# One GCN-and-LSTM kernel on one core: other banks and a later own product for the column gather, kept sums in halves, output stored in pairs

## The chip, the cores and the metric

The kernel runs on one core of a Trainium2 chip. The metric is the device time of one execution in microseconds; the median of the runs is compared. Three runs of the kernel before took 875.7, 876.4 and 877.35 us.

## The reference

Two graph layers and one LSTM run over the same 1250 rows of 512 numbers, each added to its input.

```python
def gcn2(h, h0, src, dst, norm, w1, w2, b, layer):      # beta = log(1/layer + 1), ALPHA = 0.1
    agg = segment_sum((h * norm)[src], dst) * norm
    f, f0 = agg * (1 - ALPHA), h0 * ALPHA
    return relu((1 - beta) * f + beta * (f @ w1) + (1 - beta) * f0 + beta * (f0 @ w2) + b)

h = layernorm(x) @ fc_w.T + fc_b
x = x + gcn2(gcn2(h, h, ..., layer=1), h, ..., layer=2)
u = layernorm(x)
for t in range(1250):                       # the rows are the time steps of the LSTM
    f, i, o = sigmoid([u[t], hid] @ W_f|W_i|W_o + b);  g = tanh([u[t], hid] @ W_c + b_c)
    cell = f * cell + i * g;  hid = o * tanh(cell);  hs[t] = hid
out = x + hs
```

There are 20000 edges; every array is float32.

## The kernel before, in words

N = 1250 rows stand in T = 10 tiles of R = 125; D = 512 columns are K = 4 chunks of P = 128. PSUM has 8 banks of 512 float32. A planner in the host code (`put`, lines 352 to 386) gives each product a bank and its turn there. PE waits with `wait_bank` until the product that had the bank before was emptied, and tells with `fill`; the reader tells with `empty`. Every engine works its own list strictly in order, and semaphores join the lists.

**The first layer.** The edges are turned into a dense count matrix, `y1 = h0 @ w11` is made tile by tile and emptied by DVE (`whole_rows`, L1201), scaled by a power of two and split into two float16 parts: the first by ACT (`first_parts`, L992), the second by DVE (`second_parts`, L1221). DVE's list then runs: second parts of tiles 0 to 4, the three degree banks (L1341), second parts 5 to 9, h0T scaled (L1346, `h0_scaled`), the diagonal added to w21 (L1229, `folded21`), three reciprocals, ten subtractions for the low counts, the diagonal of w12, and then the twelve results of the column gather (L1361). The column gather (`gather_columns`) goes over four chunks f of columns. For each it waits for its three banks, adds 10 tiles x 2 parts x 3 blocks of 512, 512 and 226 rows (L784), and right after it 4 x 3 products of float32 h0T with w21 (L791, "own columns"), whose last one fills the bank. The planner before deals banks 0 to 7 in turn: f = 0 has banks 0, 1, 2. Ahead of it bank 0 held the third degree product, bank 1 the row sizes, banks 2 to 5 the tiles 6 to 9 of y1, and banks 6 and 7 the other two degree products.

**The LSTM** is solved by nine sweeps over the whole sequence. A sweep has U = 16 units: chunk j of four, window i % 4 of 313 or 312 rows. For a unit PE sums four gates into four banks, DVE adds what the input gives (L1478 or L1465), ACT does sigmoid and tanh, POOL multiplies (L612), DVE runs the recurrence as a scan (L1492), ACT does tanh of the cell, POOL forms the hidden state (L616, L623, L632), and DVE forms the next operand (L1510, L1502). Sweep 5 is the freezing sweep: for each unit i `first_products(i)` makes 32 matmuls (4 gates x 2 weight parts x 4 chunks, L885) whose sum is kept, and `second_products(i)` makes 4j matmuls with j = i // 4 (L898). Units 0 to 3 alternate between banks 0 to 3 and 4 to 7; from unit 4 on the first products always use banks 0 to 3 and the second products banks 4 to 7. PE's order is first(i + 1), second(i). `first_kept_in` on DVE adds all four banks to z in one instruction (L1449), and before it has done so PE may not start the next first products:

```python
else:
    pe.wait_ge(first_kept, i - Q)                       # PE, first_products(i), i > 4
...
dve.wait_ge(first_summed, i - Q + 1)                    # DVE, first_kept_in(i)
nc.vector.scalar_tensor_tensor(out=z, in0=ps[:, 0:4, 0:w], ...).then_inc(first_kept, 1)
```

**The end.** PE turns the hidden state back into rows (`tile_to_rows`, four transposes a tile, L651) in banks 0 to 7, 0, 1, after a wait for both last units of the last sweep. DVE adds xr to each tile (`out_add`, L1441), reduces two convergence measures (L1521 to L1525), PE turns these, DVE makes a flag (L1528, L1530), and every engine but POOL reads the flag into a register and branches; the branch, a step-by-step LSTM for inputs on which the sweeps don't converge, isn't taken here. SP stores each tile as two DMAs (112 and 13 rows), waits for all 20, waits for the flag, reads it and branches.

Of the kernel before, what the change touches and what calls it, by code (L numbers as in the profile page):

```python
# [18 lines left out]
ALU = mybir.AluOpType  # L19
# [11 lines left out]
def gnn_lstm_kernel(nc, x, src, dst, fc_w, fc_b, w1_1, w2_1, b_1, w1_2, w2_2, b_2,  # L31
# [20 lines left out]
    with ExitStack() as ctx:  # L52
# [327 lines left out]
        LAST_STAGES += all_of("z", X_LATE) + [("x2T", T - 1)] + all_of("z", G * B)[X_LATE:]  # L380
        later = itertools.cycle(range(BANKS))
        for product in all_of("agg1", K * B) + all_of("y2", T) + [("size", 1)]:
# [107 lines left out]
        def is_laid(n):  # L490
            return laid_by_act(n) or laid_by_pe(n)

        def span_of(i):

            return i // Q, *WINS[i % Q]
# [4 lines left out]
        def _(sp):  # L500
# [47 lines left out]
            out_v = out.rearrange("(t p) d -> p t d", p=R)  # L548
            for t in range(T):
                wait_emptied(sp, "out", t)  # L550
                for a, b in ROWS_SPLIT:
                    sp.dma_start(out_v[a:b, t, :], out_rows[a:b, t, :]).then_inc(stored, 16)
            sp.wait_ge(stored, 16 * T * len(ROWS_SPLIT))
            sp.wait_ge(flag_ready, 1)
            with sp.If(sp.value_load(flag[0:1, 0:1], min_val=0, max_val=1) != 0):
                sp.dma_start(region(ROWS_AT, G * N), zx_kept).then_inc(zx_back, 16)
                for g, w in enumerate((W_f, W_i, W_o, W_c)):
                    sp.dma_start(wh[:, :, g, :], w[D:2 * D, :].rearrange("(k p) d -> p k d", p=P)).then_inc(wh_in, 16)
                for t in range(T):
                    wait_emptied(sp, "again", t)  # L560
                    sp.dma_start(out_v[:, t, :], xr[:, t, :]).then_inc(stored, 16)
                sp.wait_ge(stored, 16 * T * (len(ROWS_SPLIT) + 1))

# [74 lines left out]
        def _(pe):  # L638
# [134 lines left out]
            def gather_columns(parts, f, counted_):  # L773
# [3 lines left out]
                for s in range(T):  # L777
                    for m in range(parts):
# [4 lines left out]
                        for n, (a, w) in enumerate(NBLK):  # L783
                            nc.tensor.matmul(bank("agg1", f * B + n)[:, 0:w],  # L784
                                             row_parts[:, s, m // counted_, f * P:(f + 1) * P],
                                             adj[m % counted_][:, s, a:a + w], start=(s == 0 and m == 0), stop=False)
                pe.wait_ge(h0_scaled, K)
                pe.wait_ge(folded21, K)
# [30 lines left out]
            with pe.If(many != 0):  # L819
                pe.wait_ge(low_counts, T)  # L820
                for f in range(K):
                    gather_columns(4, f, 2)
            with pe.Else():
                for f in range(K):
                    gather_columns(2, f, 1)
            pe.wait_ge(folded12, K)
            for t in range(T):
# [41 lines left out]
            def first_products(i):  # L869

                n = KEEP * U + i
                j, a, w = span_of(i)
                half = 4 * (n % 2) if i < Q else 0
                if i <= Q:
                    pe.wait_ge(z_added, n + 1 - U)
                else:
                    pe.wait_ge(first_kept, i - Q)
                if is_laid(n - 2):
                    pe.wait_ge(unit_gated, 2 * n - 3)
                for late in range(2):  # L880
                    pe.wait_ge(oper_ready, min(KEEP * U, KEEP * U + i + 1 - Q * (2 - late)))
                    for q in range(4):
                        for part in range(2):
                            for k in range(K - 1, K) if late else range(K - 1):
                                mm = nc.tensor.matmul(ps[:, half + q, 0:w], w_part[part][:, k, q, j * P:(j + 1) * P],  # L885
                                                      oper[FIRST][:, k, a:a + w], start=(part == 0 and k == 0),
                                                      stop=(part == 1 and k == K - 1))
                mm.then_inc(unit_summed if i < Q else first_summed, 1)

# [59 lines left out]

            pe.wait_ge(z_added, LAST * U + 2)  # L950
            pe.wait_ge(unit_gated, 2 * len(SWEEPS) * U)
            for t in range(T):
                pe.wait_ge(hidden_ready, (LAST - KEEP) * U + Q * (K - 1) + 1
                           + sum((t + 1) * R > a for a, _ in WINS[1:]))
                tile_to_rows("out", t, hT)
            pe.wait_ge(worst_ready, 1)
            pe.wait_ge(weights_most, 2)
            nc.tensor.transpose(ps[0:1, 0, P:2 * P], worst[:, 2:3], ident[:, :])
            nc.tensor.transpose(ps[0:1, 0, 0:P], worst[:, 0:1], ident[:, :]).then_inc(worst_turned, 1)

# [15 lines left out]
        def _(act):  # L976
# [199 lines left out]

            all_sweeps(act, unit, (0, 1, -2, 2, 3), before_first=z_until)
            act.wait_ge(flag_ready, 1)
            with act.If(act.value_load(flag[0:1, 0:1], min_val=0, max_val=1) != 0):
# [8 lines left out]
        def _(dve):  # L1188
# [221 lines left out]
            def z_until(at):  # L1410

                for i in range(z_before(at - 1) + 1 if at % U else 1, z_before(at), 2):
# [13 lines left out]
                    elif i == G * B - 1:  # L1426
# [6 lines left out]

            OUT_EARLY = [range(0, WINS[0][1] // R),
                         range(WINS[0][1] // R, (WINS[2][0] + WINS[2][1]) // R)]

            def out_add(t):
# [6 lines left out]
            def first_kept_in(i):  # L1444

                j, a, w = span_of(i)
                z = z4[:, :, j, a:a + w]
                dve.wait_ge(first_summed, i - Q + 1)
                nc.vector.scalar_tensor_tensor(out=z, in0=ps[:, 0:4, 0:w], scalar=1.0 / WEIGHT_SCALE, in1=z,  # L1449
                                               op0=ALU.mult, op1=ALU.add).then_inc(first_kept, 1)  # L1450

            def unit(n, s, sw, i, k):
# [4 lines left out]
                if k == 0 and sw.keep and i >= Q:  # L1457
# [5 lines left out]
                    dve.wait_ge(unit_summed, n + 1 - U)  # L1463
                    dve.wait_ge(first_kept, i - Q + 1)
                    nc.vector.scalar_tensor_tensor(out=g, in0=ps[:, 4:8, 0:w], scalar=1.0 / (WEIGHT_SCALE * REST_SCALE),  # L1465
# [28 lines left out]
                if k == 2 and sw.less:  # L1494
                    if sw.to is None and i >= U - 2:
                        for t in OUT_EARLY[i - U + 2]:
                            out_add(t)
# [16 lines left out]
            all_sweeps(dve, unit, (0, 1, 2), {KEEP: lambda: dve.wait_ge(zx_saved, 16)}, z_until)  # L1514
            for t in range(OUT_EARLY[-1][-1] + 1, T):
                out_add(t)

            dve.wait_ge(oper_ready, len(SWEEPS) * U)
            dve.wait_ge(second_squared, 2 * K)
            for n in range(2):  # L1520
# [7 lines left out]
            nc.vector.tensor_scalar(far[:, :], ps[0:1, 0, 0:2 * P], 1.0, None, ALU.is_gt).then_inc(diff_step, 1)  # L1528
            dve.wait_ge(diff_step, 4)
# [47 lines left out]
```

## Time and profile before

| what | us |
|---|---|
| median of three runs | 876.4 |
| the profiled execution | 873.65 |
| its span | 871.9 |
| PE busy | 815.1 |
| DVE busy | 563.2 |
| ACT busy | 456.3 |
| POOL busy | 248.4 |

The span is the time between the first and the last instruction of the profile; the execution's own time is 1.75 us longer. A profile row gives start, duration, engine, line, operation, operands and, in brackets, the idle time of the engine before the row and what ended it. A float32 matmul of the program stands as two matmuls in the rows.

### The profile page before, as it was taken

The page shows a single profiled execution, that of the slowest core. Times are in us where ns is not written, and L with a number is a line of the kernel's source. Part 1 is how long each engine was busy: PE and PEld are TensorE (multiplying, and loading weights), DVE is VectorE, ACT ScalarE, POOL GpSimd, SP SyncE. Part 2 cuts the span into 40 slices and gives each one's busy share as a digit, 9 for nine tenths or more (in the row PEclk, how much of TensorE's full clock was granted, in tenths as well). Part 3 has the DMA queues.
Part 4 walks back from the last instruction along what each step waited for, and adds up shares of the span by engine and source line. Part 5 has one row for each costly group of instructions (what it writes and reads, how often), then busy time and mean ns, then how long its engine had stood idle before and what let it go on. Part 6 is the DMA issues. An engine that isn't in the chain of part 4 may idle for free.

```text
span 871.9 us, 13334 instructions
## 1 busy us (share of the span) xinstructions
PE 815.1 (93%) x4126; PEld 471.2 (54%) x4126; DVE 563.2 (65%) x1051; ACT 456.3 (52%) x938; POOL 248.4 (28%) x410
## 2 busy tenths in 40 slices
PE   4789999799999999999999999999998899999994
PEld 1344534355544444445545576666676566666673
DVE  5976766493012644523323189999984667999996
ACT  7733533411012300136565289999973234888893
POOL 3332310000000000002112066666652222666552
PEclk9899989999999999999999999999999999999997
DMA  9000001000000340111111087000000000000003
GB/s 283 36 1 1 0 1 61 2 1 1 1 0 0 106 136 25 36 36 37 48 48 37 0 353 236 2 1 2 2 1 1 2 1 1 1 1 1 2 2 118
DMA packets 18734, 35.37 MB, mean 41 GB/s; under 512 B 1428, under 2 KB 9808, under 8 KB 18291
## 3 DMA queue, kind: packets, MB, share of 16 engines
q1 hardware_dynamic: 18671, 34.55, 12.1%
q8 instruction: 38, 0.62, 0.3%
q14 instruction: 25, 0.20, 0.1%
HBM read 19.18 MB, written 15.36 MB: 40 GB/s over the span
## 4 chain that ended last, share of the span: by engine, by line
PE 88%; DVE 6%; ACT 3%; issue 2%; DMA 0%; SPq 0%; DVEq 0%; POOL 0%; POOLq 0%
PE ps L938 27%; PE ps L865 15%; PE ps L659 8%; PE ps L885 8%; PE ps L784 5%; PE ps L806 5%; PE ps L680 4%; PE ps L716 4%; PE ps L815 4%; PE ps L791 4%; DVE arena L1449 2%; DVE arena L1294 1%; PE ps L934 1%; DVE arena L1293 1%; ACT arena L1010 1%
## 5 line engine op out<-in xcount | busy, mean ns | idle before, releaser
L612 POOL TENSOR_TENSOR arena<-arena 128x313 f32<-128x313 f32 (+1 forms) x144 | 109.1, 758 | 511.6 <-ACT arena L1148 424.9
L938 PE MATMUL ps<-arena 128*128 128x313 f16 (+1 forms) x1792 | 248.8, 296 | 2.7 <-ACT ps L1167 1.8
L938 PEld LDWEIGHTS ps<-arena 128*128 128x128 f16 x1792 | 166.9, 97 | 84.3 <-ACT ps L1167 19.0
L1146 ACT ACTIVATE arena<-arena 128x939 f32<-128x939 f32 (+1 forms) x144 | 141.8, 985 | 94.1 <-DVE arena L1465 50.7
L1492 DVE TENSOR_TENSOR_SCAN arena<-arena 128x313 f32<-128x313 f32 (+1 forms) x144 | 149.3, 1037 | 7.4 <-POOL arena L612 7.1
L1478 DVE SCALAR_TENSOR_TENSOR arena<-ps,arena 128x936 f32<-128x936 f32 (+3 forms) x116 | 133.7, 1153 | 12.7 <-PE ps L885 7.8
L865 PE MATMUL ps<-arena 128*128 128x512 f32 (+1 forms) x384 | 134.6, 512 | 0.0
L865 PEld LDWEIGHTS ps<-arena 128*128 128x128 f32 x384 | 72.3, 189 | 61.3 <-issue 61.1
L1293 DVE TENSOR_SCALAR arena<-arena 125x500 bf16<-125x500 int16 x208 | 72.8, 350 | 26.9 <-PE ps L716 24.6
L885 PE MATMUL ps<-arena 128*128 128x313 f16 (+1 forms) x512 | 70.3, 296 | 7.6 <-DVE arena L1449 7.6
L659 PE MATMUL ps<-arena 128*125 128x512 f32 x160 | 72.2, 608 | 1.7 <-ACT arena L1028 1.3
L716 PE MATMUL ps<-arena 125*128 x208 | 58.9, 408 | 13.2 <-DVE arena L1294 9.3
L1171 ACT ACTIVATE arena<-arena 128x313 f32<-128x313 f32 (+1 forms) x144 | 66.2, 460 | 8.7 <-DVE arena L1492 5.1
L885 PEld LDWEIGHTS ps<-arena 128*128 128x128 f16 x512 | 48.6, 97 | 29.0 <-DVE arena L1449 11.1
L632 POOL TENSOR_TENSOR arena<-arena 128x313 f16<-128x313 f32 (+1 forms) x80 | 59.2, 740 | 8.3 <-DVE arena L1423 8.0
L1404 DVE TENSOR_SCALAR arena<-ps,bias 128x512 f32<-128x512 f32 (+1 forms) x24 | 15.5, 645 | 69.3 <-PE ps L865 69.3
L601 POOL TENSOR_TENSOR arena<-arena 125x4 f32 x104 | 35.2, 339 | 86.4 <-DVE arena L1294 60.5
L1294 DVE TENSOR_SCALAR arena<-arena 125x128 bf16<-125x128 int16 x208 | 52.8, 254 | 0.0
L659 PEld LDWEIGHTS ps<-arena 128*125 128x125 f32 x160 | 30.1, 192 | 39.2 <-issue 37.5
L784 PE MATMUL ps<-arena 125*128 125x512 f16 (+1 forms) x240 | 44.7, 347 | 6.3 <-DVE arena L1341 6.3
L806 PE MATMUL ps<-arena 125*128 125x512 f16 x200 | 44.8, 379 | 0.0
L1128 ACT ACTIVATE arena<-ps 128x312 f32<-128x312 f32 (+1 forms) x108 | 44.6, 413 | 0.3
(181 smaller groups left out, 834.7 us busy)
## 6 DMA issues: line engine op xcount, KB each, us to landing
zx_kept<-arena SPq DMA_DIRECT2D x1, 10000.0 KB, 27.2
arena<-in_L_gnn_w SPq DMA_DIRECT2D x4, 1024.0 KB, 12.2
arena<-in_x SPq DMA_DIRECT2D x5, 448.0 KB
x_kept<-arena SPq DMA_DIRECT2D x10, 224.0 KB
arena<-x_kept SPq DMA_DIRECT2D x1, 2240.0 KB
out<-arena SPq DMA_DIRECT2D x10, 224.0 KB
arena<-in_L_ffn_W_f SPq DMA_DIRECT2D x8, 256.0 KB, 2.8
arena<-in_L_ffn_W_i SPq DMA_DIRECT2D x8, 256.0 KB, 3.0
```

What stands on the lines that cost most here:

```text
L612: nc.gpsimd.tensor_tensor(g[:, 1, :], g[:, 1, :], g[:, 3, :], ALU.mult).then_inc(ig_ready, 1)
L659: mm = nc.tensor.matmul(bank(stage, t)[0:R, :], cols[:, k, t * R:(t + 1) * R], w[:, k, :], start=(k == 0), stop=(k == K - 1))
L716: mm = nc.tensor.matmul(bank("adj", n)[:, 0:KEY], slot[:, KEY:HOT], slot[:, 0:KEY], start=False, stop=False, skip_group_check=True)
L784: nc.tensor.matmul(bank("agg1", f * B + n)[:, 0:w], row_parts[:, s, m // counted_, f * P:(f + 1) * P], adj[m % counted_][:, s, a:a + w], s ...
L806: mm = nc.tensor.matmul(bank("agg2", t), adj_flat[:, at:at + P], row_parts[:, s, m // counted_, :], start=(s == 0 and m == 0), stop=(s == ...
L865: mm = nc.tensor.matmul(bank("z", t)[:, 0:w], wx[:, j, k, g, :], xT[:, k, a:a + w], start=(k == 0), stop=(k == K - 1))
L885: mm = nc.tensor.matmul(ps[:, half + q, 0:w], w_part[part][:, k, q, j * P:(j + 1) * P], oper[FIRST][:, k, a:a + w], start=(part == 0 and k ...
L938: mm = nc.tensor.matmul(ps[:, 4 * (n % 2) + q, 0:w], w_part[part][:, k, q, j * P:(j + 1) * P], oper[sw.source][:, k, a:a + w], start=(part ...
L1146: nc.scalar.activation(g[:, 0:3, :], z[:, 0:3, :], ACT.Sigmoid).then_inc(unit_gated, 1)
L1293: nc.vector.tensor_scalar(hot[:, s, h, 0:KEY], iota, now[:, s, h:h + 1], None, ALU.is_equal)
L1478: nc.vector.scalar_tensor_tensor(out=(z if sw.keep else g)[:, 0:summed, :], in0=ps[:, half:half + summed, 0:w], scalar=1.0 / sum_scale(s), ...
L1492: nc.vector.tensor_tensor_scan(cell_of(n)[:, 0:w], g[:, 0, :], g[:, 1, :], first, ALU.mult, ALU.add).then_inc(cells_ready, 1)
```

## The change

Four edits. The planner gives the twelve products of the column gather, the ten of y2 and a size the banks 2, 3, 4, 5, 1, 0, 6, 7 in turn, and the own columns of chunk f run after the gather of chunk f + 1. In the freezing sweep, from unit 4 on, the kept sum is added in two halves of two banks, each with its own signal, and PE waits before gates 0 and 2 for the half that it overwrites; the chunks are summed without the split into early and late. At the end PE starts on the tiles after the unit before the last; for tiles 5, 7 and 9 it adds xr itself, by a matmul with the identity, and turns with matmuls, and ACT copies the result out; DVE adds tile 8 only after the measures are reduced. SP stores two tiles per pair of DMAs, and it branches before it waits for the stores.

```diff
-        later = itertools.cycle(range(BANKS))
+        later = itertools.cycle([2, *held[:3], 1, 0, held[3], spare])
         for product in all_of("agg1", K * B) + all_of("y2", T) + [("size", 1)]:
             put(product, next(later))
...
+        SUMMED_BY_PE = (5, 7, 9)
...
-            for t in range(T):
-                wait_emptied(sp, "out", t)
+            for t in range(0, T, 2):
+                for m in range(t, t + 2):
+                    wait_emptied(sp, "out", m)
                 for a, b in ROWS_SPLIT:
-                    sp.dma_start(out_v[a:b, t, :], out_rows[a:b, t, :]).then_inc(stored, 16)
-            sp.wait_ge(stored, 16 * T * len(ROWS_SPLIT))
+                    sp.dma_start(out_v[a:b, t:t + 2, :], out_rows[a:b, t:t + 2, :]).then_inc(stored, 16)
             sp.wait_ge(flag_ready, 1)
             with sp.If(sp.value_load(flag[0:1, 0:1], min_val=0, max_val=1) != 0):
+                sp.wait_ge(stored, 16 * T // 2 * len(ROWS_SPLIT))
...
+            sp.wait_ge(stored, 16 * T // 2 * len(ROWS_SPLIT))
...
+            def own_columns(f):
+
                 pe.wait_ge(h0_scaled, K)
                 pe.wait_ge(folded21, K)
                 for k in range(K):
...
             with pe.Else():
                 for f in range(K):
                     gather_columns(2, f, 1)
+                    if f > 0:
+                        own_columns(f - 1)
+            own_columns(K - 1)
...
+                for q in range(4):
+                    if q % 2 == 0:
+                        if i == Q:
+                            pe.wait_ge(z_added, n + 1 - U)
+                        else:
+                            pe.wait_ge(first_kept, 2 * (i - Q) - 1 + q // 2)
+                    for part in range(2):
+                        for k in range(K):
+                            mm = nc.tensor.matmul(ps[:, q, 0:w], w_part[part][:, k, q, j * P:(j + 1) * P],
+                                                  oper[FIRST][:, k, a:a + w], start=(part == 0 and k == 0),
+                                                  stop=(part == 1 and k == K - 1))
+                    if q % 2:
+                        mm.then_inc(first_summed, 1)
...
-            pe.wait_ge(z_added, LAST * U + 2)
-            pe.wait_ge(unit_gated, 2 * len(SWEEPS) * U)
             for t in range(T):
+                if t == 0:
+                    pe.wait_ge(z_added, LAST * U + 1)
+                    pe.wait_ge(unit_gated, 2 * len(SWEEPS) * U - 2)
+                elif t == BANKS // 2:
+                    pe.wait_ge(z_added, LAST * U + 2)
+                    pe.wait_ge(unit_gated, 2 * len(SWEEPS) * U)
+                if t in SUMMED_BY_PE:
+                    wait_bank(pe, "out", t)
+                    pe.wait_ge(x_back, 16 * len(ROWS_SPLIT))
+                    nc.tensor.matmul(bank("out", t)[0:R, :], ident[0:R, 0:R], xr[:, t, :], start=True, stop=False)
                 pe.wait_ge(hidden_ready, (LAST - KEEP) * U + Q * (K - 1) + 1
                            + sum((t + 1) * R > a for a, _ in WINS[1:]))
-                tile_to_rows("out", t, hT)
+                if t in SUMMED_BY_PE:
+                    for k in range(K):
+                        mm = nc.tensor.matmul(bank("out", t)[0:R, k * P:(k + 1) * P], hT[:, k, t * R:(t + 1) * R],
+                                              ident[:, :], start=False, stop=(k == K - 1))
+                    fill(mm, "out", t)
+                else:
+                    tile_to_rows("out", t, hT)
...
+            for t in SUMMED_BY_PE:
+                wait_filled(act, "out", t)
+                empty(nc.scalar.copy(out_rows[:, t, :], bank("out", t)[0:R, :]), "out", t)
...
-                dve.wait_ge(first_summed, i - Q + 1)
-                nc.vector.scalar_tensor_tensor(out=z, in0=ps[:, 0:4, 0:w], scalar=1.0 / WEIGHT_SCALE, in1=z,
-                                               op0=ALU.mult, op1=ALU.add).then_inc(first_kept, 1)
+                for m in range(2):
+                    dve.wait_ge(first_summed, 2 * (i - Q) + m + 1)
+                    nc.vector.scalar_tensor_tensor(out=z[:, 2 * m:2 * m + 2, :], in0=ps[:, 2 * m:2 * m + 2, 0:w],
+                                                   scalar=1.0 / WEIGHT_SCALE, in1=z[:, 2 * m:2 * m + 2, :],
+                                                   op0=ALU.mult, op1=ALU.add).then_inc(first_kept, 1)
...
-                    if sw.to is None and i >= U - 2:
-                        for t in OUT_EARLY[i - U + 2]:
+                    if sw.to is None and i == U - 2:
+                        for t in range(WINS[0][1] // R):
                             out_add(t)
...
-            for t in range(OUT_EARLY[-1][-1] + 1, T):
+            late = [t for t in range(WINS[0][1] // R, T) if t not in SUMMED_BY_PE]
+            for t in late[:-1]:
                 out_add(t)
...
+            out_add(late[-1])
             dve.wait_ge(worst_turned, 1)
```

OUT_EARLY before was: tiles 0 and 1 before the last sweep's operand of unit 14, tiles 2 to 6 before that of unit 15. After it, tiles 0 and 1 stay there, and tiles 2, 3, 4 and 6 come behind unit 15. The two turned measures move from bank 0 to bank 2.

## Rows read from the trace of the kernel before

**Rows 1.** The page, the chain that ended last, shares by engine.

```profile
PE 88%; DVE 6%; ACT 3%; issue 2%; DMA 0%; SPq 0%; DVEq 0%; POOL 0%; POOLq 0%
```

**Rows 2.** Timeline, 168 to 200 us, start of the column gather.

```profile
168.25 6.23 ACT L992 ACTIVATE arena<-arena,up 125x512 f16<-125x512 f32 x10 [2.02 <-DVE up L1213]
169.00 3.40 DVE L1221 SCALAR_TENSOR_TENSOR arena<-arena,up 125x512 f16<-125x512 f32 x5 [0.73 <-ACT arena L992]
...
173.81 3.40 DVE L1221 SCALAR_TENSOR_TENSOR arena<-arena,up 125x512 f16<-125x512 f32 x5
...
173.96 12.26 PE L784 MATMUL ps<-arena 125*128 125x512 f16 x60 [6.33 <-DVE arena L1341]
...
182.85 0.89 DVE L1229 SCALAR_TENSOR_TENSOR arena<-ident,arena 128x128 f32<-128x128 f32 x4
...
199.69 0.69 DVE L1361 TENSOR_TENSOR arena<-ps,arena 128x512 f32<-128x512 f32 x1
```

**Rows 3.** Chain in order of time, the gather of chunk 1 and its own columns.

```profile
194.64 10.65 PE ps L784 x60
205.29 8.42 PE ps L791 x24
```

**Rows 4.** Windows of 1 us: window, PE busy, granted clock, DMA share, GB/s.

```profile
169.00:170.00 1.00, 0.00 (x0) 1.00 0.00 0
170.00:171.00 1.00, 0.00 (x0) 0.55 0.06 16
```

**Rows 5.** Timeline, DVE at the end of the gather's last chunk.

```profile
250.65 0.69 DVE L1361 TENSOR_TENSOR arena<-ps,arena 128x512 f32<-128x512 f32 x1 [17.22 <-PE ps L791]
```

**Rows 6.** Timeline of the freezing sweep, one period (before unit 7's first products).

```profile
676.36 1.46 DVE L1449 SCALAR_TENSOR_TENSOR arena<-ps,arena 128x1248 f32<-128x1248 f32 x1 [2.00 <-PE ps L885]
677.73 1.45 DVE L1465 SCALAR_TENSOR_TENSOR arena<-ps,arena 128x1252 f32<-128x1252 f32 x1
677.87 4.42 PE L885 MATMUL ps<-arena 128*128 128x312 f16 x32 [1.02 <-DVE arena L1449]
679.10 0.80 DVE L1492 TENSOR_TENSOR_SCAN arena<-arena 128x313 f32<-128x313 f32 x1
679.81 0.46 DVE L1510 SCALAR_TENSOR_TENSOR arena<-arena 128x312 f16<-128x312 f32 x1
```

**Rows 7.** Chain in order of time, first products of units 0 to 4; the last sum.

```profile
642.99 21.34 PE ps L885 x160
...
852.66 0.94 PE ps L938 x7
```

**Rows 8.** Line 1449: ns min/median/max, first and last start; who waited (us, times).

```profile
L1449 DVE SCALAR_TENSOR_TENSOR arena<-ps,arena x12: 1457/1460/1464, 664.3 to 730.3; 128x1252 f32<-128x1252 f32 x6, 128x1248 f32<-128x1248 f32 x6
...
  PE ps L885: 7.6, 9
```

**Rows 9.** Timeline of the end.

```profile
855.95 6.27 PE L651 MATMUL ps<-ident,arena 128*125 128x128 f32 x40 [2.36 <-issue]
...
857.95 1.25 DVE L1441 TENSOR_TENSOR arena<-arena,ps 125x512 f32<-125x512 f32 x2
...
858.60 0.73 POOL L616 TENSOR_TENSOR arena<-arena 128x312 f32<-128x312 f32 x1 [1.24 <-ACT arena L1171]
858.68 8.95 SPq L552 DMA_DIRECT2D out<-arena  x20
...
866.30 0.41 DVE L1530 TENSOR_REDUCE flag<-arena 1x1 int32<-1x256 f32 x1
```

**Rows 10.** Windows of the end: PE, PEld, DVE, ACT, POOL, clock, DMA share, GB/s.

```profile
860.00:861.00 1.00, 1.00 (x12) 1.00 (x11) 1.00 (x3) 0.26 (x2) 0.00 (x0) 1.00 0.82 254
...
868.00:869.00 1.00, 0.00 (x0) 0.00 (x0) 0.00 (x0) 0.00 (x0) 0.00 (x0) 0.50 0.88 307
```

**Rows 11.** DMA view of 866 to 872 us in 40 slices of 0.15 us.

```profile
GB/s 260 287 328 314 205 260 232 191 178 219 219 314 287 300 342 314 314 301 300 273 178 246 96 41 0 0 0 0 0 0 0 0 0 0 0 0 0 0 0 0
```

**Rows 12.** Timeline of PE at 112 us, after a register load and a loop's branch.

```profile
112.09 0.18 PE L710 MATMUL ps<-arena 125*128 125x1 bf16 x1 [0.50 <-issue]
```

More of the change, by code:

```diff
@@ L561, in _ @@
                     sp.dma_start(out_v[:, t, :], xr[:, t, :]).then_inc(stored, 16)
-                sp.wait_ge(stored, 16 * T * (len(ROWS_SPLIT) + 1))
+                sp.wait_ge(stored, 16 * T // 2 * len(ROWS_SPLIT) + 16 * T)
+            sp.wait_ge(stored, 16 * T // 2 * len(ROWS_SPLIT))
         @block.gpsimd
@@ L825, in _ @@
                     gather_columns(2, f, 1)
+                    if f > 0:
+                        own_columns(f - 1)
+            own_columns(K - 1)
             pe.wait_ge(folded12, K)
@@ L872, in first_products @@
                 j, a, w = span_of(i)
-                half = 4 * (n % 2) if i < Q else 0
-                if i <= Q:
+                if i < Q:
                     pe.wait_ge(z_added, n + 1 - U)
[L876 to L887, printed above, removed]
@@ L888, in first_products @@
-                mm.then_inc(unit_summed if i < Q else first_summed, 1)
+                    if is_laid(n - 2):
+                        pe.wait_ge(unit_gated, 2 * n - 3)
+                    for late in range(2):
+                        pe.wait_ge(oper_ready, KEEP * U + i + 1 - Q * (2 - late))
+                        for q in range(4):
+                            for part in range(2):
+                                for k in range(K - 1, K) if late else range(K - 1):
+                                    mm = nc.tensor.matmul(ps[:, 4 * (n % 2) + q, 0:w],
+                                                          w_part[part][:, k, q, j * P:(j + 1) * P],
+                                                          oper[FIRST][:, k, a:a + w], start=(part == 0 and k == 0),
+                                                          stop=(part == 1 and k == K - 1))
@@ new lines, in first_products @@
+                    mm.then_inc(unit_summed, 1)
+                    return
+                for q in range(4):
+                    if q % 2 == 0:
[3 more added lines that the diff above has]
+                            pe.wait_ge(first_kept, 2 * (i - Q) - 1 + q // 2)
+                    for part in range(2):
+                        for k in range(K):
+                            mm = nc.tensor.matmul(ps[:, q, 0:w], w_part[part][:, k, q, j * P:(j + 1) * P],
+                                                  oper[FIRST][:, k, a:a + w], start=(part == 0 and k == 0),
+                                                  stop=(part == 1 and k == K - 1))
+                    if q % 2:
+                        mm.then_inc(first_summed, 1)
@@ L948, in _ @@
             all_sweeps(pe, unit, (0,), {KEEP: lambda: pe.wait_ge(started, 3), LAST: lambda: pe.wait_ge(ident_ready, 1)})
-            pe.wait_ge(z_added, LAST * U + 2)
-            pe.wait_ge(unit_gated, 2 * len(SWEEPS) * U)
             for t in range(T):
+                if t == 0:
[8 more added lines that the diff above has]
+                    nc.tensor.matmul(bank("out", t)[0:R, :], ident[0:R, 0:R], xr[:, t, :], start=True, stop=False)
                 pe.wait_ge(hidden_ready, (LAST - KEEP) * U + Q * (K - 1) + 1
                            + sum((t + 1) * R > a for a, _ in WINS[1:]))
-                tile_to_rows("out", t, hT)
+                if t in SUMMED_BY_PE:
[5 more added lines that the diff above has]
+                    tile_to_rows("out", t, hT)
             pe.wait_ge(worst_ready, 1)
             pe.wait_ge(weights_most, 2)
-            nc.tensor.transpose(ps[0:1, 0, P:2 * P], worst[:, 2:3], ident[:, :])
-            nc.tensor.transpose(ps[0:1, 0, 0:P], worst[:, 0:1], ident[:, :]).then_inc(worst_turned, 1)
+            nc.tensor.transpose(ps[0:1, 2, P:2 * P], worst[:, 2:3], ident[:, :])
+            nc.tensor.transpose(ps[0:1, 2, 0:P], worst[:, 0:1], ident[:, :]).then_inc(worst_turned, 1)
             pe.wait_ge(flag_ready, 1)
@@ L1432, in z_until @@
                             .then_inc(weights_most, 1)
-            OUT_EARLY = [range(0, WINS[0][1] // R),
-                         range(WINS[0][1] // R, (WINS[2][0] + WINS[2][1]) // R)]
             def out_add(t):
@@ L1463, in unit @@
                     dve.wait_ge(unit_summed, n + 1 - U)
-                    dve.wait_ge(first_kept, i - Q + 1)
+                    dve.wait_ge(first_kept, 2 * (i - Q) + 2)
                     nc.vector.scalar_tensor_tensor(out=g, in0=ps[:, 4:8, 0:w], scalar=1.0 / (WEIGHT_SCALE * REST_SCALE),
@@ L1526, in _ @@
                                            in1=worst[:, 1:2], op0=ALU.mult, op1=ALU.max).then_inc(worst_ready, 1)
+            out_add(late[-1])
             dve.wait_ge(worst_turned, 1)
-            nc.vector.tensor_scalar(far[:, :], ps[0:1, 0, 0:2 * P], 1.0, None, ALU.is_gt).then_inc(diff_step, 1)
+            nc.vector.tensor_scalar(far[:, :], ps[0:1, 2, 0:2 * P], 1.0, None, ALU.is_gt).then_inc(diff_step, 1)
             dve.wait_ge(diff_step, 4)
```

## The prediction

> **What bounds the kernel now.** The first view is the page's chain of the work that ended last: 88% of it lies on PE [rows 1], so time is won where PE stands idle or runs at its lower clock, and in the stretches where no matmul is on the chain. I therefore read the chain in order of time, looked for its pieces that are not PE, and opened the timeline and the windows at three of them.
>
> The first is the start of the column gather. PE begins at 173.96 us, after 6.33 us without work, released by DVE's L1341 [rows 2]. That is the emptying of the degree banks: the gather waits for bank 0, which held the third of them, though the first part of its data was ready when ACT's first L992 ended, at 168.9 (6.23 / 10 = 0.62 each), and DVE's first second part from 169.00 + 0.68 = 169.7 [rows 2]. During the wait the granted clock fell from 1.00 to 0.5 between 170 and 171 [rows 4], from 2.4 GHz to 1.2 GHz, and so the first 60 matmuls took 12.26 us [rows 2] where later ones take 10.65 [rows 3].
>
> The second is the freezing sweep. From unit 5 on, PE ends the first products, DVE drains four banks in 1.46 us, and PE starts again 0.05 later; the short second products hide a part, 1.02 us stays idle [rows 6], 7.6 us over nine times [rows 8]. The third is the end, from the last unit's hidden state to the landing of the stores: the reader is to see 20 DMA issues in a row, 8.95 us, and 2 to 3 us after the last of them has started in which only data moves and then nothing is recorded [rows 9, 11].
>
> **Gather, banks and order.** Chunk 0 now takes banks 2, 3, 4, whose last contents (y1 tiles 6, 7, 8) DVE emptied before the size was even summed, so PE starts with the first part at 169.0. PE then needs 1.065 us per tile (10.65 / 10). Second parts come every 0.68 us from 169.7, five of them, then DVE does the degree banks, and the sixth is ready at 173.81 + 0.68 = 174.5 [rows 2]. PE, at 169.7 + 0.53 + 4 x 1.065 = 174.5 through tile 4, meets it just then and doesn't stop. Chunk 0 ends at 169.7 + 0.53 + 9 x 1.065 = 179.9, chunk 1 at 190.5 (bank 0 is free at 173.9). The own columns of chunk 0 need h0T scaled and w21's diagonal, done at 183.74 [rows 2]: directly after chunk 0 they would have waited 3.8 us, one chunk later nothing. They end at 190.5 + 8.42 = 199.0. Here a new wait appears. The gather of chunk 2 wants bank 2, the first result of chunk 0, and DVE gets to its first L1361 only at 199.69, busy until then with its own list, which hangs on nothing that moves; it ends at 200.4 [rows 2]. PE stands 1.45 us. The next such point costs nothing: DVE starts the drain of the first block 1.2 us before the own columns end (250.65 against 251.86) and takes 0.69 [rows 5]. The rest is 2 x 10.65 + 3 x 8.42 = 46.6 us, so own columns of chunk 3 end at 247.05. Before, it was 173.96 + 12.26 + 3 x 10.65 + 4 x 8.42 = 251.85 [rows 2, 3]. **Gain 4.8 us.** Everything behind (y2, the second layer, z) hangs on PE or on what PE releases and moves as one; y2's turn in its banks is no tighter, eight products apart as before. Bounds: if PE's 1.3 us pause before 169.0 costs the clock, 1.6 (12.26 less 10.65) comes off: 3.2. If DVE's list were done earlier, the 1.45 goes too: 6.3. In the trace the clock was still 1.00 from 169 to 170, with PE idle since 167.6 [rows 2, 4], so I take 4.8.
>
> **Freezing sweep, kept sums in halves.** PE's matmuls don't change in number. Dense, 160 take 21.34 us, 0.133 each, 4.27 for 32 [rows 7]. Signals now come after gates 1 and 3. DVE drains the first half while PE sums gates 2 and 3 (2.1 us), the second half while PE does the second products and gates 0 and 1 of the next unit (at least 2.6 us). A half costs 0.73 us if its time goes by elements, 1.46 at the most; I take 0.8, close to half, since the row is long. PE then waits nowhere. From the drain of unit 4's sum at 664.35 to that of unit 15's at 730.3 PE has 11 x 32 matmuls of first products and 4 x (4 + 8) + 2 x 12 = 72 of second ones, 424 x 0.1334 = 56.6 us, in place of 65.9 [rows 8]. **Gain 9.2 us** (9.3, less 0.1 for rounding and the two more signals). That is more than the 7.6 us of idle, as each stop also costs the refilling of the pipe: 4.42 for 32 behind a stop [rows 6], 4.27 without. Is DVE fast enough? Its list in a period is 2 x 0.8 + 1.45 + 0.80 + 0.46 = 4.3 us and the shortest period is now 36 x 0.133 = 4.8, not 6.0 as before [rows 6]; ACT and POOL have less to do in it. Behind the second half wait, on DVE, the add of the second products, the scan and the next operand, and they waited for the same moment before; the first half stands ahead of them in time that was idle. What is late next is the changeover into sweep 6, where DVE, ACT and POOL run a chain from unit 15's second products; it starts 9.2 us earlier and isn't shortened. Bounds: 7.1, if halves leave a rest of idle at the four shortest periods, and 9.5.
>
> **The end.** PE may turn tiles from 853.6, when its last sum is done [rows 7], not 855.95, but tile 7 needs POOL's last hidden window, 858.60 + 0.73 = 859.33 [rows 9], which nothing moves. Tiles 5, 7 and 9 cost PE 0.86 for xr and 0.86 for the turning (8.42 us for 5000 columns of float32 [rows 3]); a turned tile costs 0.33 at the full clock (12 in 1 us [rows 10]). From 856.0 on: tile 4 856.3, xr of 5 857.2, tile 5 858.3, 6 858.6, 7 860.4, 8 860.7, 9 862.4. DVE adds tiles 0 and 1 until 859.2 as before, then 2, 3, 4, 6 at 0.62 each behind the last two operands of 0.46 each (the second done at 860.05), to 862.5, reduces until 863.1, adds tile 8 until 863.8, and has the flag at 864.7, not 866.7. ACT copies 5, 7, 9, otherwise idle, at about 0.62, by 863.1. SP issues pairs at 859.25, 861.3, 862.2, 863.0 and 863.85 and is through at 864.7 instead of 867.6. But the transfers then bound: before, with an issue every 0.45 us, they ran at 254 GB/s and 0.82 of the engines; with the queue full at 307 and 0.88 [rows 10]. Four pairs, 2.05 MB, from 862.1 at 320 GB/s take 6.4 us, with a ragged last 0.3: landed at 868.8, not 869.6 [rows 11]. So 3 us of earlier issue give 0.8. The branch: from 869.6 to the end of the span, 871.9, are 2.3 us for SP's wake-up, its flag load, branch and end. Load and branch now lie under the stores. The nearest row has 0.50 us for PE with a register load and a branch [rows 12]; bounds 0 and 2.3. I take 0.5. **Gain 1.3 us**, bounds 0 (254 GB/s: landing at 870.1) and 3.1. The Trainium skill, "DMA: Bandwidth & Descriptors", section "Anatomy of one DMA", says that most of a DMA's fixed 2 us is the receipt of the write; by that the 2.3 us are hardly the branch's, and the sum stays as it is or loses the 0.5.
>
> **Sum:** 4.8 + 9.2 + 1.3 = 15.3 us of the profiled execution, 873.65 to 858.35. The median of the runs stood 2.75 above it, so 876.4 - 15.3 = 861.1 us.
>
> **The rivals.** (a) DVE becomes the bound in the freezing sweep: with halves above 0.8 us and a wait before each, the periods of units 4 to 7 become some 5.2 us, and 1.6 to 2.1 us of the gain stay away: 863.0. For it: only 0.5 us of slack; against: all its inputs are early. (b) The gather starts at 1.2 GHz after all, or the first chunk starves at the degree banks: 862.7. (c) The end runs at 1.2 GHz. Half clock doubles PE's costs: tile 5 at 860.0, 7 at 864.0, 9 at 868.0, its store lands near 871.6 and the span's end comes 1.5 us later than before instead of 1.3 earlier: 863.9. Against it: PE no longer idles 2.36 us before the tiles [rows 9], and the clock was back at 1.00 under transposes alone [rows 10]. The Trainium skill, "TensorE: Matmul & The Clock Gate", section "Part 4: PE-mode transpose", says that transposes don't count as PE being busy, which would give (c); the trace disagrees by that 1.00. In the same case I count transfers that stay at 254 GB/s, 862.4. (d) Slower: the freezing sweep, now without its pauses, is granted a lower clock. At 1.2 GHz each us of matmul costs another; to eat up 15.3 us, 15.3 of its 56.6 us of matmul would have to run so, and more than that makes it slower, at the worst 876.4 + 41 = 917. Against it: units 0 to 4 run dense without such a price, 0.133 us a matmul for 21 us [rows 7]. (e) Either half of the change does nothing: without the sweep's gain 870.3, without the gather's 865.9; the semaphore counts speak against both.
>
> **How the numbers follow.** Forecast 0.60, (a) 0.12, (b) 0.09, (c) 0.13, (d) 0.02, (e) 0.04. The low end takes all upper bounds, 6.3 + 9.5 + 3.1 = 18.9, to 857.5; I stop at 857.8. The high end takes the lower ones, 3.2 + 7.1 + 0 = 10.3, to 866.1; I take 866.0. Left out are (d), most of (e) and stacked misses. A measurement can tell 0.2%, 1.8 us, from no change: faster 0.97, same 0.01, slower 0.02.
>
> **What would show it.** Right: PE's first gather matmul about 0.7 us after the first L992 starts, 60 of them in some 10.9 us, one PE stop of 1.5 us before chunk 2, none in the freezing sweep and 4.8, 5.3 and 5.9 us from unit to unit, 424 matmuls in 56.6 us; SP's last issue 7 us before the end and DMA above 300 GB/s. Wrong: idle on L885 behind L1449's successor, a clock of 0.5 at the gather or at the tiles, stores at 254 GB/s.

## The result and the profile after

The changed kernel takes 861.11 us (median of four, 860.34 to 862.91) against 876.05 for the kernel before in the same series (873.37 to 877.35): a ratio of 0.9836, 95% interval 0.9808 to 0.9864. The forecast was 861.1. On a second chip it was 860.74 against 875.36, 0.9835 (0.9814 to 0.9856). The total is met; of its three terms one was too high, one nearly exact, and the third came out of two errors that cancel.

| us, profiled executions | before | after |
|---|---|---|
| execution, span | 873.65, 871.9 | 862.91, 861.2 |
| 40 matmuls of y1 ahead of the gather | 17.27 | 18.97 |
| scale (DVE's `up` row starts) to the end of the own columns | 83.8 | 80.3 |
| freezing sweep, first matmul to the drain of unit 15's sum | 87.3 | 77.9 |
| last unit's sum drained (start) to the end of the span | 18.2 | 18.3 |

The two spans differ by 10.7 us, less than the medians (14.9). 2.1 us of that come from ahead of every edit: the profiled execution of after reached the scale 2.1 us later, 1.7 of it in y1's matmuls.

**Gather.** Timeline of the changed kernel; the bracket is the engine's idle time and what the profile names as its end.

```profile
170.12 0.15 DVE L1253 TENSOR_SCALAR up<-half_exp 128x1 int32<-128x1 int32 x1
...
170.31 6.23 ACT L1029 ACTIVATE arena<-arena,up 125x512 f16<-125x512 f32 x10 [2.03 <-DVE up L1253]
171.07 3.40 DVE L1261 SCALAR_TENSOR_TENSOR arena<-arena,up 125x512 f16<-125x512 f32 x5 [0.73 <-ACT arena L1029]
...
172.35 23.14 PE L788 MATMUL ps<-arena 125*128 125x512 f16 x120 [2.65 <-ACT arena L1029]
...
202.71 0.69 DVE L1401 TENSOR_TENSOR arena<-ps,arena 128x512 f32<-128x512 f32 x1 [0.86 <-PE ps L797]
```

The degree banks no longer hold PE: 172.35 lies ahead of their emptying. But PE starts 2.2 us after the scale, where the prediction's 169.0 against 168.06 was 0.94. And DVE waits for PE at the first result, so the stop before chunk 2 that was forecast is not there. Windows of 1 us on PE (busy, granted clock, DMA share, GB/s) show what the pause costs:

```profile
171.00:172.00 1.00, 0.00 (x0) 1.00 0.00 0
172.00:173.00 1.00, 0.65 (x2) 0.71 0.06 16
173.00:174.00 1.00, 1.00 (x4) 0.50 0.00 0
```

The clock falls to 1.2 GHz just as PE begins, and chunks 0 and 1 take 23.14 us in place of 2 x 10.65.

What PE's sequencer did in the pause stands in the view of the branch's own line (duration in ns, start in us), the kernel before first. The last line is the DMA view of 168.4 to 172.4 us in the changed kernel, where one packet of 16 KB is all that moved:

```profile
L819 PEldq COMPARE_BRANCH  x1: 3482/3482/3482, 166.4 to 166.4; - x1
...
L825 PEldq COMPARE_BRANCH  x1: 3622/3622/3622, 168.4 to 168.4; - x1
...
q8 instruction: 1, 0.02, 2.0%
```

PE's jump over the untaken way lasts until 172.1 us, 0.3 us ahead of its first matmul. Before, it was over at 169.9, under the wait for the degree banks.

**Freezing sweep.** Chain in order of time, the sums of units 4 and 5, the first period, and the last turn:

```profile
658.63 8.56 PE ps L907 x64
667.19 0.53 PE ps L921 x4
667.73 4.25 PE ps L907 x32
...
719.45 1.61 PE ps L921 x12
721.13 1.47 DVE arena L1504
```

No piece of DVE stands between PE's any more (compare the 1.46 us of [rows 6]); a period is 4.78 us. PE's line 907 has no idle time in the profile. A half drain takes 0.81 us:

```profile
L1487 DVE SCALAR_TENSOR_TENSOR arena<-ps,arena 128x626 f32<-128x626 f32 x12 | 9.7, 808 | 6.9 <-PE ps L907 6.9
...
L1487 DVE SCALAR_TENSOR_TENSOR arena<-ps,arena 128x624 f32<-128x624 f32 x12 | 9.6, 804 | 5.1 <-PE ps L907 5.1
```

**The end.** SP's issues one by one, then the DMA view from 846 to 861.2 us in 40 slices of 0.38 us:

```profile
848.51 0.34 SPq L555 DMA_DIRECT2D out<-arena  x1
...
850.56 0.32 SPq L555 DMA_DIRECT2D out<-arena  x1
...
851.45 0.92 SPq L555 DMA_DIRECT2D out<-arena  x1
...
852.96 0.90 SPq L555 DMA_DIRECT2D out<-arena  x1
...
855.20 0.46 SPq L555 DMA_DIRECT2D out<-arena  x1
```

```profile
DMA  0000000019999379999989989999889831000001
GB/s 0 0 0 0 0 0 0 0 38 291 286 269 329 135 237 296 280 280 313 291 307 318 275 307 313 329 280 237 269 259 334 275 129 32 11 16 27 16 0 43
```

Once the queue is full an issue takes 0.92 us instead of 0.34: SP is through at 855.66, 12.7 us after the last unit's sum, where the prediction had 11.0. From the second pair on the bulk flows at 289 GB/s in the mean of the slices (237 to 334) and is over at 858.5; then single packets trickle until 860.4, and 0.8 us later the span is over (the last slice is 16 KB on the instruction queue, not a store). Before, it was 2.2 us from the last data to the end.

### The profile page after: what moved, and what is told of

It is laid out like the page before. It is cut to its first block, busy times and chain, and to the rows that moved or that the text cites. A ratio compares the mean times of both kernels' runs of the same rounds, so it can differ in the third digit from the quotient of the medians.

```text
span 861.2 us, 13362 instructions
## 1 busy us (share of the span) xinstructions
PE 815.9 (95%) x4144; PEld 473.2 (55%) x4144; DVE 563.1 (65%) x1060; ACT 458.0 (53%) x941; POOL 248.5 (29%) x410
## 4 chain that ended last, share of the span: by engine, by line
PE 88%; DVE 5%; ACT 3%; issue 2%; DMA 0%; POOL 0%; SPq 0%; DVEq 0%; POOLq 0%
PE ps L961 27%; PE ps L876 16%; PE ps L663 8%; PE ps L907 6%; PE ps L788 5%; PE ps L812 5%; PE ps L684 4%; PE ps L821 4%; PE ps L797 4%; PE ps L720 4%; PE ps L893 2%; PE ps L921 1%; DVE arena L1334 1%; DVE arena L1333 1%; PE ps L957 1%
## 5 line engine op out<-in xcount | busy, mean ns | idle before, releaser
L961 PE MATMUL ps<-arena 128*128 128x313 f16 (+1 forms) x1792 | 248.8, 296 | 2.7 <-ACT ps L1204 1.8
L961 PEld LDWEIGHTS ps<-arena 128*128 128x128 f16 x1792 | 166.9, 97 | 84.4 <-ACT ps L1204 19.0
L1517 DVE SCALAR_TENSOR_TENSOR arena<-ps,arena 128x936 f32<-128x936 f32 (+3 forms) x116 | 133.7, 1153 | 12.6 <-PE ps L893 7.8
L720 PE MATMUL ps<-arena 125*128 x208 | 57.6, 398 | 15.6 <-DVE arena L1334 10.1
L907 PE MATMUL ps<-arena 128*128 128x313 f16 (+1 forms) x384 | 53.0, 295 | 0.0
L720 PEld LDWEIGHTS ps<-arena 125*128 x208 | 18.7, 97 | 49.2 <-issue 37.4
L907 PEld LDWEIGHTS ps<-arena 128*128 128x128 f16 x384 | 37.0, 96 | 14.2
## 6 DMA issues: line engine op xcount, KB each, us to landing
arena<-in_L_gnn_w SPq DMA_DIRECT2D x4, 1024.0 KB, 13.2
```

What stands on the lines that cost most here:

```text
L720: mm = nc.tensor.matmul(bank("adj", n)[:, 0:KEY], slot[:, KEY:HOT], slot[:, 0:KEY], start=False, stop=False, skip_group_check=True)
L907: mm = nc.tensor.matmul(ps[:, q, 0:w], w_part[part][:, k, q, j * P:(j + 1) * P], oper[FIRST][:, k, a:a + w], start=(part == 0 and k == 0), ...
L961: mm = nc.tensor.matmul(ps[:, 4 * (n % 2) + q, 0:w], w_part[part][:, k, q, j * P:(j + 1) * P], oper[sw.source][:, k, a:a + w], start=(part ...
L1517: nc.vector.scalar_tensor_tensor(out=(z if sw.keep else g)[:, 0:summed, :], in0=ps[:, half:half + summed, 0:w], scalar=1.0 / sum_scale(s), ...
```

## The experiments

Every kernel ran beside the kernel before on the same chip, and each ratio is to that. "Scale to own" is the time from the start of DVE's `up` row to the end of the last own columns, "tail" from the start of the last unit's drain to the end of the span. Theory H is what the trace of after suggested, P the prediction.

### Each part alone

The gather's banks and order alone:

> The kernel before with the bank order of the column gather and the later own columns alone. Theory H (read in the trace after): PE starts the gather not when the first part is there but 2.65 us after the row sizes, held up by its own branch around the gather, and starts at half clock; from the scale's end to the end of the own columns 80.2 us in place of 83.6, so -3.4 us. Rival P (the prediction): start 0.75 us after the scale, full clock, one 1.45 us stop before chunk 2; -4.8 us.

Measured: 0.9939 (0.9920 to 0.9958), 5.3 us by the ratio; in the trace scale to own is 80.2 and the last unit's drain comes 3.6 us earlier than before. The trace is H's number, the clock drop included (chunks 0 and 1 in 23.11). The timed value leans to P, but not all of it is the gather's: in the profile the tail too is shorter, 17.2 us against 18.2. The last data came 0.5 us earlier, and PE's branch at the end took 0.32 us instead of 3.47 and no longer ends the span (see "What bounds the end"). 3.6 and 1.0 make 4.6 us, inside the timed interval of 3.7 to 7.0.

The halves alone:

> The kernel before with the halves of the freezing sweep alone. H and P alike: no idle time on the kept products, -9.3 us (from the first matmul of the freezing sweep to the start of the dense part of the next sweep 96.9 us in place of 106.3). Rival D (DVE is the bound): -7.5 us.

Measured: 0.9892 (0.9873 to 0.9911), 9.5 us; the last drain starts at 844.27, not 853.70, 9.4 us earlier. D is out.

The end alone:

> The kernel before with the changes at the end alone (PE and ACT sum tiles 5, 7, 9, stores in pairs, SP branches before it waits). P: -1.3 us, the span ends 16.9 us after the last unit's sum is added instead of 18.2. H: 0.0 us, as in the trace after, where the last store's stragglers move the end back to 18.3 us behind the same moment.

Measured: 0.9979 (0.9964 to 0.9994), 1.8 us faster, where P said 1.3 and H nothing. The profiled execution had a tail of 18.4 us and would have said H. One profile of this stage is not enough, as the next run shows.

The changed kernel as it is:

> The changed kernel unaltered, as the anchor of this chip. H: -12.8 us by the sum of its parts (3.4 + 9.4 + 0). P: -15.3 us. In H what the medians show beyond 12.8 us comes from the clock in the stage before the gather, which one profiled run had at 1.0 and the other at 0.5 for 3.5 us.

Measured: 0.9835, 14.4 us by the ratio; scale to own 80.05, tail 16.7. Relative to the scale, the last drain is 12.8 us earlier than before in the first profile of this kernel and 13.1 in the second. H's last sentence finds no support: in both profiles of this kernel the y1 matmuls are the slow ones (18.97 us), in that of the kernel before the quick ones (17.27). In the second profile the rest is the end, whose tail is 1.5 us shorter.

### What holds up the start of the gather

```diff
-            with pe.If(many != 0):
-                pe.wait_ge(low_counts, T)
...
-            with pe.Else():
-                for f in range(K):
-                    gather_columns(2, f, 1)
+            for f in range(K):
+                gather_columns(2, f, 1)
+                if f > 0:
+                    own_columns(f - 1)
```

> The changed kernel without PE's branch round the column gather (the way for more than 2047 edges between two blocks, not taken with these inputs, is left out of that one place). H (the branch holds the start up and costs the clock): PE's first gather matmul 0.75 us after DVE writes the scale, not 2.0 to 2.2; clock 1.00; chunks 0 and 1 in 21.3 to 21.6 us, not 23.1; then the 1.45 us stop before chunk 2 that the prediction had; from the scale to the end of the own columns 78.9 to 79.1 us in place of 80.2, so 1.2 us faster than the changed kernel. Rival (the third part from ACT releases PE, as the trace's row names it): the start stays at 2.1 us and nothing changes.

Timeline of this kernel:

```profile
169.85 0.15 DVE L1246 TENSOR_SCALAR up<-half_exp 128x1 int32<-128x1 int32 x1
...
170.90 21.65 PE L788 MATMUL ps<-arena 125*128 125x512 f16 x120 [1.49 <-ACT arena L1022]
...
202.43 3.79 PE L788 MATMUL ps<-arena 125*128 125x512 f16 x20 [1.45 <-DVE arena L1394]
```

PE starts 1.05 us after the scale, the clock stays at 1.00, and the stop before chunk 2 appears with the forecast 1.45 us. Scale to own is 79.3. So PE's jump over the untaken way was the hidden wait, and the name in the bracket of the row after, the third part from ACT, was not its cause. The Trainium skill, "Runtime: NRT & Kernel Launch", section "Instruction fetch mechanics", says that a taken branch whose target isn't in the fetched window has to wait for the target's page; this agrees with the start at 1.05 us without the branch and at 1.95 to 2.3 in five profiles with it, and with the packet on the instruction queue, which is missing here. The timed median, 861.14 (0.9839), doesn't resolve 0.8 us.

The branch can be kept and moved ahead of PE's wait for the squares, where matmuls of y1 are still queued:

```diff
-                + all_of("deg", len(DEGS)) + [("size", 0)])
+                + [("size", 0)] + all_of("deg", len(DEGS)))
...
             with pe.If(many != 0):
+                for stage, i in TAIL[AT:]:
+                    tail_product(stage, i)
...
             with pe.Else():
+                for stage, i in TAIL[AT:]:
+                    tail_product(stage, i)
```

> The changed kernel with the branch round the gather moved ahead of the row sizes, and the sizes ahead of the degree sums. H: the branch now passes while PE has nothing to do anyway, the degree matmuls (2.1 us) fill the time until the first part is there, the gather starts at 1.00 of the clock 3.9 us after the last y1 matmul in place of 4.9 and takes 21.3 us for two chunks; with the 1.1 us stop that is then left before chunk 2 some 1.5 us faster than the changed kernel. Rival: the branch ahead of the sizes delays the scale by its full length, and the gain is given back: 0 to +1 us.

```profile
166.19 0.36 PE L670 MATMUL ps<-row_sq,ones_f 125*128 125x10 f32 x2 [0.96 <-ACT arena L1029]
166.41 2.35 PE L761 MATMUL ps<-arena,ones_f 125*128 125x500 f32 x6
...
168.59 21.47 PE L793 MATMUL ps<-arena 125*128 125x512 f16 x120
...
199.72 6.45 PE L793 MATMUL ps<-arena 125*128 125x512 f16 x35 [1.24 <-DVE arena L1410]
...
L830 PEldq COMPARE_BRANCH  x1: 3302/3302/3302, 157.4 to 157.4; - x1
```

The last line is the branch's own: it is over at 160.7 us, while PE still works through y1 until 165.2. The sizes are released by ACT's squares, not by the branch, so it cost nothing; the degree sums fill the time until the parts come, and PE goes from y1 to the own columns with one pause of 0.96 us. The gather starts 3.3 us behind the last y1 matmul (4.9 in after), and from that matmul to the end of the own columns it takes 81.2 us in place of 83.0. Median 858.18, 0.9821 (0.9796 to 0.9845): the lowest so far, though the interval overlaps with that of the changed kernel.

Its remaining stop is DVE's list, from which one item can go elsewhere:

```diff
-            diagonal(w12, (1.0 - ALPHA) * (1.0 - BETA[1]), scaled12, folded12)
...
                 if i == 0:
+                    diagonal(w12, (1.0 - ALPHA) * (1.0 - BETA[1]), scaled12, folded12)
```

> The branch-first kernel, with the diagonal of w12 (0.9 us of DVE's list) behind the first result of the gather instead of ahead of it. If the PE stop before chunk 2 is DVE's list and nothing else, it shrinks from 1.24 to 0.4 us, and the kernel gets 0.8 us faster. Rival: the stop is set by something else (the bank's own filling), and stays.

The waits between 195 and 206 us now have:

```profile
PE ps L793 <- DVE arena L1409: 0.4, 1, 0.4
```

The stop shrinks from 1.24 to 0.4 us, and the stage from 81.2 to 80.4. The rival is out. Time: 858.65 us, 0.9813 (0.9794 to 0.9831), 16.4 us faster than before by the ratio and 2 us ahead of the changed kernel, within the intervals.

### Whether the later own columns matter

> The kernel before with the other banks alone; the own columns of chunk 0 stay right behind its gather. They have to wait until 15.7 us after the scale for h0T and w21; the gather of chunk 0 ends 14.6 us after it, so PE stops 1.1 us there and nowhere before chunk 2: 81.3 us from the scale to the end of the own columns, 2.5 us faster than before and 1.1 us slower than with both edits. Rival: the later own columns do nothing, 80.2 us.

```profile
183.76 8.64 PE ps L791 x24
192.41 10.65 PE ps L784 x60
```

The own columns of chunk 0 begin 15.8 us after the scale, when DVE has the diagonal done; scale to own is 81.7 against 80.2 with both edits. Median 872.71, 0.9973 (0.9959 to 0.9987), 2.4 us faster than before. So the banks give 2.1 us in the trace and the order 1.5.

### What bounds the end

SP waiting for the stores ahead of its branch again:

```diff
+            sp.wait_ge(stored, 16 * T // 2 * len(ROWS_SPLIT))
             sp.wait_ge(flag_ready, 1)
```

> The changed kernel, with SP waiting for the stores before it reads the flag and branches. H: from the last data on the queue to the end of the span 2.0 us, as in three profiles with the old end (1.8, 2.2, 2.3), in place of 0.9, so 1.1 us slower. The prediction's size for this was 0.5.

Output stored tile by tile, on the branch-first kernel:

```diff
-            for t in range(0, T, 2):
-                for m in range(t, t + 2):
+            STORES = [(t, t + 1) for t in range(T)]
+            for c, d in STORES:
+                for m in range(c, d):
```

> The branch-first kernel, its output stored tile by tile in 20 DMAs as before, the rest of the new end kept. H (the transfers bind, not SP's issues): last data 15.2 to 15.8 us behind the last sum, about where the pairs land it, without the trickle of single packets until 17.4 that three of five profiles with pairs show; the end of the span 16.1 to 16.7 us behind that sum. P (the prediction: fewer issues let the stores end earlier): SP is through at 5.0 + 9.0 = 14.0 us, the data lands at 16.0, the end is at 16.9 or later, up to 0.7 us slower than the quickest pairs.

All ten tiles added by DVE, on the same kernel:

```diff
-        SUMMED_BY_PE = (5, 7, 9)
+        SUMMED_BY_PE = ()
```

> The branch-first kernel with all ten tiles added by DVE (none by PE and ACT), pairs and the early branch kept. The last tile is then ready 11.7 us behind the last sum instead of 9.9 and the flag about 12.4 instead of 10.7. H: the queue of stores is full until 15.5 anyway, so the span's end moves by less than 0.3 us, unless the last pair's 512 KB, issued at 11.8, land after the rest (11.8 + 0.8 + 1.7 = 14.3 alone): no. P: half of the 1.9 us shows, about +0.9.

The times: 861.42 (0.9842) with SP waiting first, 861.40 (0.9835, 0.9812 to 0.9857) with single tiles, 861.03 (0.9833, 0.9813 to 0.9853) with DVE alone. The last two stand beside 0.9821 of their base, and none of the differences is clear of the intervals. The profiles of all kernels, counted from the start of the last unit's drain (last data read to 0.2 us from the DMA view in steps):

| kernels | flag | last data | from it to the end |
|---|---|---|---|
| old end (before, gather alone, sweep alone, banks alone) | 13.0 to 13.2 | 15.6 to 16.0 | 1.6 to 2.2 |
| new end, SP waits first | 10.7 | 16.2 | 1.6 |
| new end, pairs or mixed sizes, early branch (seven) | 10.7 | 16.0 to 17.6 | 0.6 to 0.8 |
| new end, single tiles | 10.7 | 16.2 | 0.7 |
| new end, DVE adds all | 12.6 | 16.2 | 2.0 |

The seven are the changed kernel twice, the end alone, without branch, branch first, w12 later and the combined one. Four things are in it.

Two engines can end the span. In ten profiles it ends 0.2 us after SP's last step, in four (the kernel before, sweep alone, banks alone, DVE adds all) 0.35 us after PE's branch on the flag. The lines of the two branches, in pairs, for the kernel before (its span ends at 871.9 us), gather alone (867.3) and DVE adds all (859.0):

```profile
L962 PEldq COMPARE_BRANCH  x1: 3466/3466/3466, 868.1 to 868.1; - x1
L555 SPq COMPARE_BRANCH  x1: 50/50/50, 871.0 to 871.0; - x1
...
L969 PEldq COMPARE_BRANCH  x1: 322/322/322, 864.6 to 864.6; - x1
L555 SPq COMPARE_BRANCH  x1: 50/50/50, 866.9 to 866.9; - x1
...
L1008 PEldq COMPARE_BRANCH  x1: 4300/4300/4300, 854.3 to 854.3; - x1
L557 SPq COMPARE_BRANCH  x1: 55/55/55, 855.5 to 855.5; - x1
```

PE's branch starts 1.0 to 1.4 us after the flag and takes 3.5 to 5.7 us, except in gather alone and without branch, where it takes 0.3. With DVE adding all, SP has branched at 855.5, but the late flag lets PE's branch run until 858.6; that is where its 2.0 us come from.

The early branch on SP is worth 0.9 us (1.6 with SP waiting first, 0.7 in the mean of the seven), where the prediction took 0.5. Where the old end shows more, 0.5 to 0.7 us of it is PE's branch outlasting SP's, and the flag at 10.7 instead of 13.0 took that away.

The data does not land earlier than before in any kernel, though it is ready 1 to 2 us earlier; with DVE adding all the last tile comes 1.8 us later than with PE's help and the last data no later. So the transfers bind, and pairs or single tiles make no difference to that.

In three of the seven profiles, all with a tail near 18.3 us, a trickle of about 5 packets per 0.4 us goes on until 17.6, which takes the branch's gain back; what decides whether it comes is open.

### Combined

Branch first, w12 later, and this order of stores:

```diff
+            STORES = [(0, 1), (1, 2), (2, 3), (3, 4), (4, 6), (6, 8), (8, 9), (9, 10)]
```

> Branch first, w12's diagonal later, and stores of single tiles for 0, 1, 2, 3, 8 and 9 and pairs in between, so that the queue never runs empty at the start and the last DMA is small. H: 0.8 us from the gather as in the run with w12 alone, and the last data 15.2 us behind the last sum, 0.3 to 0.8 us earlier: 1.1 to 1.6 us faster than branch first, 856.9 against a kernel before at 875.

Measured: 859.40, 0.9815 (0.9797 to 0.9834), no faster than w12 later with plain pairs. The stop of the gather is 0.4 us as there; the last data comes at 16.4, not 15.2. The second half of the expectation failed. Its profiled execution also ran 1.8 us late before y1 began.

## Why the prediction was right, and where not

- **Gather: mis-sized, 4.8 forecast, 3.4 to 3.8 measured.** The step that failed is "so PE starts with the first part at 169.0", and with it "the clock was still 1.00 ..., so I take 4.8". The list of what PE does between the sizes and the gather left out its branch. Before, the branch lay under the 6.33 us wait for the degree banks; the change took that cover away and its end surfaced, 0.9 to 1.3 us of the 3.3 to 3.7 that it takes ([rows 12], 0.50 us behind a loop's branch, is no measure for it), and the pause cost 1.5 us more in clock (23.14 us for two chunks against 21.65 without the branch). In return PE came late enough that DVE's list no longer stopped it (1.45 us). Without the branch everything else of the step stood as written: 1.45 us of stop, 79.3 us against 79.0 worked out. Rival (b) named the slow clock with nearly the right price (1.6), not its reason.
- **Own columns one chunk later: right.** With banks alone they wait, as worked out, for h0T and w21; 1.5 us lost.
- **Freezing sweep: right.** 9.2 forecast, 9.4 measured, the half drain 0.81 against 0.8, periods of 4.78 us against 4.8. Counting matmuls at their dense rate gave it; the 7.6 us of idle on the line would have been 1.8 too little. Rivals (a) and (d) did not occur: no idle, and the clock stayed at its higher level.
- **The end: right in its sum only, 1.3 forecast, 1.8 (0.5 to 3.2) measured.** "SP ... is through at 864.7" failed: the issues behind earlier stores take longer, by 1.7 us in all. "Landed at 868.8" failed: 15.1 us after the last drain was worked out, 16.0 to 17.6 came; the bulk flowed at 289 GB/s, not 320, and the last packets and the gap between the first and second pair were not in it. "2.3 us for SP's wake-up, its flag load, branch and end" failed too: from SP's load to its branch it took 0.9 us, not 0.5, and some 0.5 us was PE's own branch, which the sum put at nothing. The doubt that the receipt of the write fills this time isn't borne out: SP went on 0.5 us after the last packet. Rival (c), PE at half clock, did not occur: the clock was 1.00 through all ten tiles.
- **Sum.** 15.3 forecast; 14.9 and 14.6 us between the medians on the two chips; 3.5 + 9.4 + 1.8 = 14.7 by the parts, the first two from the traces. The timed values of the three parts make 16.6 us, more than the whole, but within their intervals. That the forecast meets the median to 0.01 us is luck: the gather's term was 1.0 to 1.4 us too high, the end's 0.5 too low, and the median before came out at 876.05, not 876.4.

## What to carry to other kernels

When a wait is removed, list everything that lay under it on the waiting engine, its sequencer's branches and register loads too: the timeline of the engine has no row for them, and they become the next wait; the view of the branch's own line tells when it began and how long it took. Put a branch ahead of a wait, where its engine still has work queued, and give the time up to the data short work that isn't urgent. A stall between dense stretches is worth its period less the dense rate of the work in it, which is more than the idle time the profile prints.

## What was not expected of the hardware

- The bracket of a row can name the wrong releaser: "ACT L1029" stood at a wait that went away with the branch.
- The 40 y1 matmuls ahead of the gather took 17.27 to 17.29 us in seven profiles and 18.97 to 18.98 in seven others, the latter with the granted clock at 0.50 for some 3 us, from 148.2 to 150.3 us on, after the same short pauses of PE. Both come with kernels that are the same up to there, so a profile of each of two kernels can differ by 1.7 us for nothing in the edits. What picks the level is open.
- PE's taken branch over a long untaken way took 3.3 to 3.7 us at the gather in thirteen profiles. At the end, with the stores under way, it took 3.5 to 5.7 us in twelve and 0.3 in two. Both kernels with 0.3 were changed only in code far ahead of the end, so an edit elsewhere may move the end by some 0.5 us; why it does is not shown.
- With 448 KB per DMA, SP's issue took 0.6 to 1.2 us from the third pair on and 0.32 to 0.34 in the first two. With 224 KB per DMA it stayed at 0.32 to 0.43 until the last tile, which took 1.0.
